# Causal attention scores in float32r row tiles of two heads, instead of bf16 stacks of one head

**Profiler page.** How to read it: one execution, slowest core, us unless ns; L and a number is a source line. 1 busy time by engine, 2 the same in 40 slices (tenths; PEclk the granted TensorE clock), 3 DMA queues, 4 the chain that set the end, 5 groups by cost and what they waited for, 6 DMA issues and landing times.

```text
span 2153.9 us, 43322 instructions
## 1 busy us (share of the span) xinstructions
PE 2040.9 (95%) x12352; PEld 871.0 (40%) x12352; DVE 1701.4 (79%) x2536; ACT 1422.3 (66%) x2730; POOL 387.7 (18%) x843
## 2 busy tenths in 40 slices
PE   6769999999999999999899999998999999979997
PEld 5623333333333333333233333332333333358886
DVE  6878888888778888887688888886888888867774
ACT  4527777777667777777577777775777777744443
POOL 6641111111010101010101010101010101023443
PEclk9969999999989999999899999998999999989999
DMA  5531010010100101010101010101010101000000
GB/s 175 154 88 22 10 23 12 20 18 14 21 13 1 31 1 31 2 31 2 32 1 31 1 31 2 31 1 32 1 31 2 31 1 31 1 1 20 19 19 20
DMA packets 33556, 54.23 MB, mean 25 GB/s; under 512 B 6714, under 2 KB 29626, under 8 KB 30266
## 3 DMA queue, kind: packets, MB, share of 16 engines
q1 hardware_dynamic: 28922, 48.00, 9.0%
q10 hardware_dynamic: 4416, 3.55, 0.5%
HBM read 34.48 MB, written 16.78 MB: 24 GB/s over the span
## 4 chain that ended last, share of the span: by engine, by line
PE 87%; issue 5%; DVE 3%; POOL 2%; ACT 2%; DMA 1%; SPq 0%; POOLq 0%; DVEq 0%; ACTq 0%
PE ps L845 27%; PE ps L883 25%; PE ps L809 21%; PE ps L935 4%; PE ps L953 4%; PE ps L826 3%; PE ps L812 1%; PE ps L921 1%; ACT prob L676 1%; POOL prob L503 1%; POOL xT_lo L496 1%; DVE mx L1077 1%; PE ps L819 1%; DMA qk_parts<-prob 1%; PE ps L908 1%
## 5 line engine op out<-in xcount | busy, mean ns | idle before, releaser
L1077 DVE TENSOR_REDUCE mx<-ps 128x1 f32<-128x1024 f32 (+7 forms) x1306 | 1296.2, 1030 | 288.0 <-PE ps L809 237.9
L676 ACT ACTIVATE prob<-ps 128x512 f32<-128x512 f32 (+3 forms) x2304 | 1184.4, 560 | 432.2 <-PE ps L883 419.0
L883 PE MATMUL ps<-qs,ks 98*128 98x512 bf16 (+3 forms) x2304 | 716.6, 368 | 17.1 <-issue 9.0
L809 PE MATMUL ps<-ks,qs 96*128 96x512 bf16 (+3 forms) x2348 | 634.2, 369 | 16.1 <-ACT prob L624 8.5
L845 PE MATMUL ps<-prob,vh 128*32 128x512 f32 (+3 forms) x4608 | 615.1, 577 | 18.9 <-POOL prob L550 18.2
L883 PEld LDWEIGHTS ps<-qs,ks 98*128 98x128 bf16 x2304 | 186.3, 97 | 653.9 <-ACT prob L676 577.3
L550 POOL TENSOR_SCALAR_AFFINE_SELECT prob<-prob 128x128 f32<-128x128 f32 x512 | 146.8, 294 | 1019.5 <-ACT prob L676 980.5
L809 PEld LDWEIGHTS ps<-ks,qs 96*128 96x128 bf16 x2348 | 224.7, 99 | 224.4 <-DVE mx L1077 29.1
L845 PEld LDWEIGHTS ps<-prob,vh 128*32 128x32 f32 x4608 | 90.9, 108 | 174.7 <-issue 119.7
L536 POOL TENSOR_TENSOR attn_sb<-osum,rden 128x64 f32 x128 | 37.6, 294 | 530.4 <-DVE rden L1106 530.4
L663 ACT ACTIVATE acc_s<-ps 128x512 f32<-128x512 f32 x128 | 76.4, 597 | 75.3 <-PE ps L845 75.3
(11 more groups left out here) (96 smaller groups left out, 1304.6 us busy)
## 6 DMA issues: line engine op xcount, KB each, us to landing
qk_parts<-prob SPq DMA_DIRECT2D x32, 384.0 KB, 2.6
ks<-qk_parts SPq DMA_DIRECT2D x96, 128.0 KB
qs<-qk_parts SPq DMA_DIRECT2D x16, 384.0 KB
qs<-shift SPq DMA_DIRECT2D x264, 1.0 KB
x_sb<-in_L_attn_x SPq DMA_DIRECT2D x8, 512.0 KB, 4.2
qs<-qk_parts SPq DMA_DIRECT2D x16, 256.0 KB
out_dram<-y SPq DMA_DIRECT2D x8, 512.0 KB, 3.0
attn_sb<-in_L_ffn_W ACTq DMA_DIRECT2D x2, 1024.0 KB, 6.4
```

Of the source, the lines that this page charges most:

```text
L676: nc.scalar.activation(prob[:, (4 * st + k) % RING, col:CH], bank(EXP_BANK + (4 * st + k) % EXP_BANKS)[:, col:CH], ACT.Exp).then_inc(exp_d ...
L809: last = mm(dst[:, 0:cols], qs[hb % 2][0:PAIRS, i * P:(i + 1) * P], ks[hb % 2][0:PAIRS, u * CH:u * CH + cols], start=True, stop=not diag)
L883: mm(bank(EXP_BANK + (4 * st + k) % EXP_BANKS)[:, col:CH], ks[hb % 2][0:AUG, j * P:(j + 1) * P], qs[hb % 2][0:AUG, c * CH + col:(c + 1) * ...
L1077: v.tensor_reduce(mx[:, c % 2, i % TC, us[0] // 2:us[0] // 2 + 1], ps[:, at:at + 2, :].rearrange("p a n -> p (a n)")[:, 0:sum(max_cols(i, ...
```

**Old kernel.**

| what | value |
| --- | --- |
| median time of 2 runs | 2158.28 us (2156.34 to 2160.21) |
| span of the profiled execution | 2153.9 us |
| TensorE (PE) busy | 2040.9 us, 95% |
| VectorE (DVE) busy | 1701.4 us, 79% |
| ScalarE (ACT) busy | 1422.3 us, 66% |
| GpSimd (POOL) busy | 387.7 us, 18% |
| chain that ended last | PE 87%, issue 5%, DVE 3% |

**Computes.**

```python
def block(x):                                   # x: (1, 4096, 256)
    x = x + layernorm(attention(layernorm(x)))
    x = x + layernorm(relu(layernorm(x) @ W1 + b1) @ W2 + b2)    # 256 -> 1024 -> 256
    return x

def attention(x):                               # 16 heads of 16 columns
    q, k, v = x @ Wq + bq, x @ Wk + bk, x @ Wv + bv
    scores = einsum('bhqd,bhkd->bhqk', q, k) / 4
    scores = where(causal, scores, -100000.0)
    return (softmax(scores) @ v) @ Wo + bo
```

**Change tried.** It touches every stage up to the last one.

- q and k are split in two float32r parts, not three bf16 parts. Three products of parts (48 rows) stand in for one float32 product. A head takes 48 rows and two shift rows, and two heads lie in one buffer, from partition 0 and from partition 64.
- The work goes by units of a pair of heads and a chunk of 512 queries (64 units, before 128). A fixed schedule by steps replaces the plan: a step is one key block for two heads (1,152 steps).
- In each step TensorE issues one half of a values product (256 of the 512 columns), the exponential's scores of both heads, one entry of scores for the maximum of both heads (two adjacent banks), in that order. The causal product on the diagonal is done in two parts of 64 rows for each head.
- PSUM: two slots of two banks for the maximum, three banks for the exponential, one to accumulate.
- Values: four column groups stand for two heads times two key blocks; 17 columns of values are loaded where 32 were.
- VectorE no longer splits the shift: GpSimd does, and ScalarE copies it from PSUM. In the first stage one VectorE operation makes the second part of q or k, where VectorE and GpSimd had three.
- The loops over heads are written out, and x is loaded again for the last stage.

```diff
-    PARTS = 3
-    PAIRS = 6 * HD
-    AUG = PAIRS + 2
+    PARTS = 2
+    PROD = 3 * HD
+    AUG = PROD + 2
+    HALF_P = P // 2
+    HALF = CH // 2
...
-    RING_BANKS = 5
-    EXP_BANKS = 2
+    RING_SLOTS = 2
+    EXP_BANKS = 3
...
+    def values_step(q, half):
+
+        u, jq = QUADS[q]
+        return 2 * (q + BEHIND) + (half if jq < 2 * UNITS[u][1] + 1 else 0)
...
             def split(c):
...
+                for n in range(SPLITS):
+                    bias = (bqs_t, bk_t)[n // KD][:, n % KD:n % KD + 1]
+                    dve.wait_ge(qk_high, c * SPLITS + n + 1)
+                    v.scalar_tensor_tensor(parts[:, n, 1, :], bank(2 + n), bias, f32(parts[:, n, 0, :]), ALU.add,
+                                           ALU.subtract).then_inc(qk_low, 1)
...
-            def score_max(at, need, hb, i, us):
-
-                if need is not None:
-
-                    pe.wait_ge(ring_read, need)
-                for u in us:
-                    dst, cols, diag = bank(at + u - us[0]), max_cols(i, u), u == i // TC
-                    last = mm(dst[:, 0:cols], qs[hb % 2][0:PAIRS, i * P:(i + 1) * P], ks[hb % 2][0:PAIRS, u * CH:u * CH + cols],
-                              start=True, stop=not diag)
-                    if diag:
-                        last = mm(dst[:, cols - P:cols], identb[:, :], causal_neg[:, :], start=False, stop=True)
+            def score_exp(s, h):
+
+                u, j = STEPS[s]
+                p, c = UNITS[u]
+                n, col = exp_slot[s] + h, exp_col(c, j)
+                if j == 0 and h == 0:
+
+                    pe.wait_ge(shift_in[u % 2], (u // 2 + 1) * 64)
+                if n >= EXP_BANKS:
+                    pe.wait_ge(score_read, n - EXP_BANKS + 1)
+                row = h * HALF_P
+                mm(bank(EXP_BANK + n % EXP_BANKS)[:, col:CH], ks[p % 2][row:row + AUG, j * P:(j + 1) * P],
+                   qs[p % 2][row:row + AUG, c * CH + col:(c + 1) * CH], start=True, stop=True).then_inc(scores_filled, 1)
+
+            def max_bank(e, h):
+                return bank(2 * (entry_slot[e] % RING_SLOTS) + h)
+
+            def hide_future(e, h):
+
+                u, t, b = ENTRIES[e]
+                at, row = t * P, h * HALF_P
+                for rows in range(2):
+                    last = mm(max_bank(e, h)[:, at:at + P], ident_rows[row:row + HALF_P, rows, :],
+                              future_rows[row:row + HALF_P, rows, :], start=False, stop=(rows == 1))
                 last.then_inc(ring_filled, 1)
...
+            def score_max(e, h):
+
+                u, t, b = ENTRIES[e]
+                p, c = UNITS[u]
+                i, cols, row = c * TC + t, max_cols(c, t, b), h * HALF_P
+                last = mm(max_bank(e, h)[:, 0:cols], qs[p % 2][row:row + PROD, i * P:(i + 1) * P],
+                          ks[p % 2][row:row + PROD, b * CH:b * CH + cols], start=True, stop=(b < c))
+                if b < c:
+                    last.then_inc(ring_filled, 1)
+                else:
+                    hide_future(e, h)
...
+            def values(q, half):
...
+                for h in range(2):
+                    for k in range(2):
+                        group = 32 * (2 * h + k)
+                        first, end = value_cols(c, jq, k, half)
+                        last = mm(bank(ACC_BANK)[group:group + HD + 1, first:end], vh[:, 2 * jq + k, 2 * p + h, :],
+                                  prob[:, q % QUADS_IN_RING, h, k, first:end], start=(jq == 0 and half == 0),
+                                  stop=(jq == 2 * c + 1))
                 last.then_inc(pv_done, 1)
...
+            for s in range(-PROLOGUE, NS + TAIL):
+                if s == 0:
+                    pe.wait_ge(v_evacuated, 2 + 2 * C)
+                q = s // 2 - BEHIND
+                for half in halves(q) if 0 <= q < NQ else ():
+                    if values_step(q, half) == s:
+                        values(q, half)
+                es = list(entries_at[s])
+                scored = 0 <= s < NS
+                if scored:
+                    score_exp(s, 0)
+                    score_exp(s, 1)
+                for e in es:
+                    free_entry(e)
+                    score_max(e, 0)
+                    score_max(e, 1)
+                if s in sums_at:
+                    turn_sums(sums_at[s])
+                if s in shift_at:
+                    turn_shift(shift_at[s])
...
+            def row_max(e):
+
+                u, t, b = ENTRIES[e]
+                c, r = UNITS[u][1], entry_slot[e]
+                at, cols = 2 * (r % RING_SLOTS), max_cols(c, t, b)
+                if t == 0 and b == 0 and u > 1:
+
+                    dve.wait_ge(negm_ready, u - 1)
+                dve.wait_ge(ring_filled, ring_fills[r])
+                v.tensor_reduce(mx[:, u % 2, :, t, b], ps[:, at:at + 2, 0:cols], axis=AX.X,
+                                op=ALU.max).then_inc(ring_read, 1)
```

More of the change, by code:

```diff
@@ L1 @@
+import math
 import concourse.bass as bass
@@ new lines, in sandwich_block_kernel @@
+    AUG = PROD + 2
+    HALF_P = P // 2
+    HALF = CH // 2
+    NP = H // 2
+    UNITS = [(p, c) for p in range(NP) for c in (range(C) if p % 2 == 0 else range(C - 1, -1, -1))]
+    NU = len(UNITS)
+    STEPS = [(u, j) for u, (p, c) in enumerate(UNITS) for j in range(TC * (c + 1))]
+    ENTRIES = [(u, t, b) for u, (p, c) in enumerate(UNITS) for t in range(TC) for b in range(c + 1)]
+    QUADS = [(u, jq) for u, (p, c) in enumerate(UNITS) for jq in range(2 * (c + 1))]
+    NS, NQ = len(STEPS), len(QUADS)
@@ L55, in sandwich_block_kernel @@
     QUADS_IN_RING = 3
-    RING = 4 * QUADS_IN_RING
-    RING_BANKS = 5
-    EXP_BANKS = 2
-    ACC_BANK = RING_BANKS + EXP_BANKS
+    RING_SLOTS = 2
+    EXP_BANKS = 3
+    EXP_BANK = 2 * RING_SLOTS
+    ACC_BANK = EXP_BANK + EXP_BANKS
     H_BANKS = 2
[L61 to L177, removed]
@@ L181, in sandwich_block_kernel @@
[L181 to L191, removed]
+    STACK_DMAS = 8
@@ new lines, in sandwich_block_kernel @@
+    step_of = {}
+    for s, (u, j) in enumerate(STEPS):
+        step_of.setdefault(u, s)
+    last_entry = {u: e for e, (u, t, b) in enumerate(ENTRIES)}
+    last_quad = {u: q for q, (u, jq) in enumerate(QUADS)}
+    BEHIND = 2
+    SHIFT_STEPS = 8
+    due = {step_of[u] - SHIFT_STEPS: last_entry[u] + 1 for u in range(NU)}
+    PROLOGUE = 20
+    TAIL = 2 * BEHIND + 8
+    entries_at, entered = {}, 0.0
+    for s in range(-PROLOGUE, NS + TAIL):
+        rate = 1.0
+        if s >= 0:
+            rate = max([1.0 if u_first < NS - TC * (C + 1) * C // 2 else 0.0 for u_first in (s,)] +
+                       [(n - entered) / (d - s + 1) for d, n in due.items() if d >= s and n > entered])
+        first = math.ceil(entered - 1e-9)
+        entered = min(float(NS), entered + rate)
+        entries_at[s] = range(first, math.ceil(entered - 1e-9))
@@ new lines, in sandwich_block_kernel @@
+    assert entered == NS
+    step_of_entry = {e: s for s, es in entries_at.items() for e in es}
+    assert all(step_of_entry[last_entry[u]] <= step_of[u] - SHIFT_STEPS + 1 for u in range(2, NU))
+    split_at = {step_of_entry[last_entry[u]] + 2: u for u in range(NU)}
+    shift_at = {step_of_entry[last_entry[u]] + 4: u for u in range(NU)}
+    assert len(split_at) == len(shift_at) == NU
+    def values_step(q, half):
+        u, jq = QUADS[q]
+        return 2 * (q + BEHIND) + (half if jq < 2 * UNITS[u][1] + 1 else 0)
@@ new lines, in sandwich_block_kernel @@
+    copy_at = {values_step(last_quad[u], 1) + 1: u for u in range(NU)}
+    sums_at = {values_step(last_quad[u], 1) + 3: u for u in range(NU)}
+    assert len(copy_at) == len(sums_at) == NU
+    entry_slot, sums_slot, ring_fills = {}, {}, []
+    exp_slot, shift_slot, score_slots = {}, {}, 0
+    for s in range(-PROLOGUE, NS + TAIL):
+        for e in entries_at[s]:
+            entry_slot[e] = len(ring_fills)
+            ring_fills.append((ring_fills[-1] if ring_fills else 0) + 2)
+        if s in sums_at:
+            sums_slot[sums_at[s]] = len(ring_fills)
+            ring_fills.append(ring_fills[-1] + 1)
+        if 0 <= s < NS:
+            exp_slot[s] = score_slots
+            score_slots += 2
+        if s in shift_at:
+            shift_slot[shift_at[s]] = score_slots
+            score_slots += 1
@@ new lines, in exp_col, with max_cols, value_cols, halves @@
+    def exp_col(c, j):
+        return max(0, j - TC * c) * P
+    def max_cols(c, t, b):
+        return CH if b < c else (t + 1) * P
+    def value_cols(c, jq, k, half):
+        first = 0 if c == 0 and jq == 0 else exp_col(c, 2 * jq + k)
+        return max(first, half * HALF), (half + 1) * HALF
+    def halves(q):
+        u, jq = QUADS[q]
+        return [1] if jq == 2 * UNITS[u][1] + 1 else [0, 1]
+    product_of, products = {}, 0
+    for q in range(NQ):
+        for half in halves(q):
+            products += 1
+            product_of[q, half] = products
@@ L193, in sandwich_block_kernel @@
+    diagonals = {}
```

(177 more changed lines are left out.)

382 lines of the change are left out of this document (115 added, 267 removed).

**Effect.** Change in run time: -3.0%.

The changed kernel takes 2,091.94 us (median of 2 runs, 2,087.61 to 2,096.26) against 2,158.28 us. The ratio is 0.970 (95% interval 0.964 to 0.977): 3% faster, where 1,865 us was forecast.

A forecast was written before the change was run, and what follows sets the result against it. TensorE was taken as the limit, with VectorE second and ScalarE close. The terms 105 + 25 + 1,463 + 275 sum to 1,868 us; the prediction was 1,865 us, range 1,750 to 2,010 us.

The forecast's parts named there:

- the first stage and the lead of the maxima: Before the first step: 105 us to the first stage's end and 25 us for the maxima to run ahead.
- 1,152 steps of 1.27 us: Attention loop on TensorE: each step 0.57 + 0.4 + 0.3 us, together 1,463 us.
- 275 us for the last stage: After attention: the last stage stays at about 275 us.
- Half a values product: TensorE, each step: an estimated 0.5 us and 0.07 more for its start.
- the exponential's pair: TensorE, each step: both heads' scores for the exponential, taken as 0.4 us because of a wait in their middle.
- the maximum's pair: TensorE, each step: both heads' scores for the maximum, about 0.3 us with the gap if the row tiles overlap.
- VectorE's maxima: Second limit: 896 full reductions at 1.22 us and 256 diagonal at about 0.8, 1,300 us; 55 more for sums and maxima.
- ScalarE's exponentials: ScalarE in attention: 2,304 exponentials, at most 0.595 us each, about 1,230 us with copies.
- the two 64-row tiles run side by side: Score products on TensorE: if the tiles overlap, a pair costs about 0.3 us with its gap.
- a float32r product holds TensorE no longer than a bf16 product did: TensorE products: 512 float32r columns start every 0.235 us, so the type costs no more columns than bf16.
- 0.07 us per half for its start: Values product on TensorE: each half pays 0.07 us on top of an estimated 0.5 us.
- The way to the other side: Score pairs: row tiles do not overlap, both pairs cost 0.47 us and more, a step 1.55 us, total about 2,190 us.

The follow-up runs named there:

- Without the six waits in the loop: The changed kernel with the six stack loads of pairs 2 to 7 issued transfer by transfer over the steps, pair 1's load left one block: 1,986.5 us.
- the cured kernel: The changed kernel with the stack loads of pairs 1 to 7 all spread over the steps: 1,940.59 us.

**Why the prediction had the direction and missed the size.**

The forecast was 1,865 us (its sum is 1,868): 130 us for the first stage and the lead of the maxima, 1,152 steps of 1.27 us (1,463 us; a step is one key block for two heads) and 275 us for the last stage. Measured were 2,091.94 us against 2,158.28 us before, a ratio of 0.970 (0.964 to 0.977), so faster by 3% where 14% was forecast. In the profiled execution of 2,085.9 us the first step came at 195.8 us, the steps took 1,629 us and the last stage 261 us.

**The step that failed is that the sum has no term for any transfer: it lets TensorE go from step to step without a wait.** The main cause of the shortfall is the load of split q and k for the next pair of heads, a DMA that the forecast left out altogether. Each pair of heads loads 3 MB (the stack). The eight transfers go into the queue that also carries the shift (minus the row maximum, 8 KB per unit), without which the exponential's scores can't start. Four of the eight carry two parts of 16 rows each. While they run, the share of the 16 DMA engines is 0.13, as of two engines, at 52 GB/s, for 40 us. The shift stands behind them and landed 39 us after its issue. TensorE waited for it for 134.1 us in all: 47.1 ahead of the first step, and six times 10 or 18 us in the loop, 84.6 us together. DMA holds 12% of the chain that ended last, where it held 1% in the kernel before. Three edits, each by itself, show it. With the loads spread over the steps, the kernel took 1,940.59 us. With the loads left in blocks and the shifts moved to GpSimd's queue, it took 1,946.78 us, and no transfer of a shift needed more than 10.1 us to land. With everything in its old place and queue, and only the two-part transfers written as twice as many of one part, it took 1,956.99 us, and the wait fell from 134.1 to 19.4 us. So the delay needs both: transfers that use few engines, and the shift in the same queue behind them. Each of the three edits alone gives back 135 to 151 us of the 227 us by which the forecast was missed.

The page "DMA: Bandwidth & Descriptors" of the Trainium skill (section "Why a DMA increments its semaphore by 16 and not by 1") says that a transfer runs on the largest number of engines up to 16 that divides the size of the slowest dimension (the first one that isn't 1) on both sides. By that rule a transfer of two parts gets two engines and one of 16 rows gets 16; the trace agrees, with a share of 0.13 at 52 GB/s, and so does the run with one-part transfers, with shares of mostly 0.7 to 0.9. The same page (section "Queues, rings and completion order") says that an engine takes the work of one queue in order and alternates between queues. By that rule a shift in GpSimd's queue passes the load; the run that did so agrees, with shifts that landed after 2.3 to 8.5 us while a load was under way.

**The waits cost more than their length, through the clock.** After an idle 18 us TensorE ran for 15 us at 1.2 GHz, with values halves of 0.98 us in place of 0.56. Without the six waits in the loop the kernel took 1,986.5 us, 105 us less, of which 85 us were the waits; the other 20 us fit the slow stretches behind them, though no run separates the two. The forecast had no such term.

**The step on TensorE was forecast rightly.** Half a values product was taken as 0.57 us, the exponential's pair as 0.40 and the maximum's pair as 0.30, 1.27 in all; undisturbed they are 0.56, 0.43 and 0.24 us, 1.23 in all, against 1.5 us per step's worth of work before. VectorE's maxima took 1,287.6 us for a forecast of 1,300, and ScalarE's exponentials 1,168.5 us for 1,230 with copies; that last figure does not follow from the forecast's own price, as 2,304 exponentials at 0.595 us would be 1,371 us. Where the gain comes from was also right: the two 64-row tiles run side by side. With both heads on the same rows, at the same clock of 1.2 GHz, a maximum pair took 0.85 us for 0.43 and an exponential pair 1.15 for 0.72. And a float32r product holds TensorE no longer than a bf16 product did: a pair of 512-column products side by side costs 0.24 us, where in the kernel before one bf16 product cost 0.22.

**What the step left out.** With all loads spread, the steps took 1,533 us from first to last, 1.33 us each: 70 us above the 1,463 us of the forecast. The stretch to 200 us (mean clock 0.60), the turns of the sums and the shift (up to 0.63 us each) and the four diagonal products per diagonal entry are not in the 1.27; no run prices them one by one. The first step came at 147.6 us for the 130 of the forecast, 18 us late. TensorE still waits 30.6 us for the last parts, whose store stands in the same queue behind the first stack load. That this load holds them is shown in part: with the two-part transfers written as one-part transfers the same wait was 14.4 us. No run moved the store. The last stage took 266 us for 275. These differences, 70 + 18 - 9 = 79 us, lead from the sum of 1,868 us to the 1,947 us of that run's profiled execution, as they must, since the three stages make up both; what they show is that the steps hold most of what the cured kernel still misses.

**The halves were judged as a cost alone.** The forecast charged 0.07 us per half for its start. With one piece per two steps, made from the kernel with spread loads, the time rose from 1,940.59 to 2,137.99 us: the product of about 1.0 us is followed on the chain by the next scores, which wait for one of their three banks, and ScalarE's exponentials hold 15% of the chain, where they held 4%. The step was 1.51 us, where halves give 1.33. That the halves bring this was not seen.

**The way to the other side did not happen.** It was that the row tiles don't overlap, at 2,190 us. The overlap was there, and the measured 2,091.94 us came from the waits. Its price for the missing overlap can't be checked at the full clock: the run with both heads on the same rows took 3,884 us, as the clock stayed at 1.2 GHz.

**What to carry to other kernels.**

When a change makes the compute loop faster or its loads larger, price the small transfers on the path as well: find what stands ahead of them in their queue, and for how long. Read the DMA share beside the GB/s: the load that ran at about a tenth of the engines here was one whose shape used few of them, and writing it as more transfers, of one part each, was nearly the whole cure. A product that can be cut in two may be worth a second start where another engine waits for the scores behind it.

**What the runs showed of the hardware that was not expected.**

With both products of a pair on partitions 0 to 63, the granted clock was 0.50 from 100 us on to the end of the attention stage (3,520 us), while TensorE was busy for 1000.00 of 1000 us in two windows inside it. This is one run. The changed kernel, with the same instructions on partitions 0 to 63 and 64 to 127, came back to 1.00 after 15 us of work behind a wait of 18 us. With all loads spread it took longer: about 42 us at 0.50 from 147 us on, with TensorE busy for 51.48 of 53 us. So busy time alone didn't bring the clock back. The page "TensorE: Matmul & The Clock Gate" of the Trainium skill (section "What's actually happening") has the clock set by how busy the engine has been; the run with shared rows does not agree with it if busy means the time in which instructions run; what counts instead stays open.

The weight load of a float32r product took 187 ns on average (L775 of the changed kernel), that of a bf16 product 97 ns (L883 of the kernel before), for 128 columns each.
